# A decoder block on one core: the four attention projections as three products of float16 parts

## What was changed

Weights, context, x1T and oT are each kept as two float16 parts: the value (scaled for weights and context) rounded to float16, and the rest. A projection sums high x high, high x low and low x high. Weights and context are scaled by the inverse roots of their mean squares in the pass that makes the parts, and the scales are taken out again where the banks are read. ScalarE makes each high part and VectorE each low part. GpSimd no longer reorders weights, and VectorE instead of GpSimd makes the small tables of scales. The tables of order are new throughout.

```diff
-        w_k, w_v, w_q, w_o = (sb(f"w_{n}", [P, CT, D], F32) for n in "kvqo")
+        w_k, w_v, w_q, w_o = (sb(f"w_{n}", [P, 2, CT, D], F16) for n in "kvqo")
...
+            PRODUCTS = ((0, 0), (0, 1), (1, 0))
+
             def across_channels(g, name, w, xT):
                 take(g, ringA, name)
                 for e in range(2):
-                    for c in range(CT):
-                        ins = pe.matmul(bankA[ringA.slot(g, name)][:, e * T:(e + 1) * T], w[:, c, e * P:(e + 1) * P],
-                                        xT[:, c, :], start=c == 0, stop=c == CT - 1)
+                    for i, (c, (a, b)) in enumerate((c, ab) for c in range(CT) for ab in PRODUCTS):
+                        ins = pe.matmul(bankA[ringA.slot(g, name)][:, e * T:(e + 1) * T], w[:, a, c, e * P:(e + 1) * P],
+                                        xT[:, b, c, :], start=i == 0, stop=i == len(PRODUCTS) * CT - 1)
...
             def across_tokens(bank, xT, w):
                 for n in range(NT):
-                    for c in range(CT):
-                        ins = pe.matmul(bank[:, n * D:(n + 1) * D], xT[:, c, n * P:(n + 1) * P], w[:, c, :],
-                                        start=c == 0, stop=c == CT - 1)
+                    for i, (c, (a, b)) in enumerate((c, ab) for c in range(CT) for ab in PRODUCTS):
+                        ins = pe.matmul(bank[:, n * D:(n + 1) * D], xT[:, a, c, n * P:(n + 1) * P], w[:, b, c, :],
+                                        start=i == 0, stop=i == len(PRODUCTS) * CT - 1)
...
 # ScalarE
+            def context_first(g):
+                if g >= 2:
+                    act.wait_ge(*ringA.filled(g - 2, "kT"))
+                    act.wait_ge(*ringA.filled(g - 2, "v"))
+                act.wait_ge(*crs_s.at(g))
+                act.activation(cs[g % 2][:, 0], cT[g % 2][:, :, :], ACT.Copy, scale=crs[:, g, 1, 0:1]).then_inc(ch_s.sem, 1)
+            def first_weights(n, dst, raw):
+                act.wait_ge(wsc_s, 1)
+                i = "kqvo".index(n)
+                for c in range(CT):
+                    d, r = in_order(n, dst[:, 0, c, :], raw[:, c, :])
+                    ins = act.activation(d, r, ACT.Copy, scale=wsc[:, 0, i:i + 1])
+                ins.then_inc(wh_s[n], 1)
...
-                act.activation(flat(x1T), bankA[ringA.slot(g, "x1T")][:, :], ACT.Copy)\
-                   .then_inc(ringA.free_sem(g, "x1T"), 1)
+                act.activation(flat(x1s[:, 0]), bankA[ringA.slot(g, "x1T")][:, :], ACT.Copy).then_inc(x1h_s.sem, 1)
...
-                act.activation(flat(oT), bankA[ringA.slot(g, "oT")][:, :], ACT.Copy)\
-                   .then_inc(ringA.free_sem(g, "oT"), 1)
+                act.activation(flat(oTs[:, 0]), bankA[ringA.slot(g, "oT")][:, :], ACT.Copy).then_inc(oh_s.sem, 1)
...
 # VectorE
+            def context_second(g):
+                dve.wait_ge(*ch_s.at(g))
+                dve.scalar_tensor_tensor(cs[g % 2][:, 1], cT[g % 2][:, :, :], crs[:, g, 1, 0:1], cs[g % 2][:, 0],
+                                         ALU.mult, ALU.subtract).then_inc(cl_s.sem, 1)
+            def second_weights(n, dst, raw):
+                dve.wait_ge(wh_s[n], 1)
+                i = "kqvo".index(n)
+                for c in range(CT):
+                    (d, r), (h, _) = (in_order(n, dst[:, p, c, :], raw[:, c, :]) for p in (1, 0))
+                    for e in ((0, 1) if n in "kq" else (slice(None),)):
+                        ins = dve.scalar_tensor_tensor(d[:, e], r[:, e], wsc[:, 0, i:i + 1], h[:, e],
+                                                       ALU.mult, ALU.subtract)
+                ins.then_inc(wl_s[n], 1)
+            def x1T_(g):
+                dve.wait_ge(*x1h_s.at(g))
+                dve.tensor_tensor(flat(x1s[:, 1]), bankA[ringA.slot(g, "x1T")][:, :], flat(x1s[:, 0]), ALU.subtract)\
+                   .then_inc(ringA.free_sem(g, "x1T"), 1)
+            def oT_(g):
+                dve.wait_ge(*oh_s.at(g))
+                dve.tensor_tensor(flat(oTs[:, 1]), bankA[ringA.slot(g, "oT")][:, :], flat(oTs[:, 0]), ALU.subtract)\
+                   .then_inc(ringA.free_sem(g, "oT"), 1)
...
-                dve.tensor_tensor(flat(x2[g % 2]), bankA[ringA.slot(g, "wo")][:, :], flat(x1[g % 2]), ALU.add)\
-                   .then_inc(ringA.free_sem(g, "wo"), 1)
+                dve.scalar_tensor_tensor(flat(x2[g % 2]), bankA[ringA.slot(g, "wo")][:, :], oscale[:, g:g + 1],
+                                         flat(x1[g % 2]), ALU.mult, ALU.add).then_inc(ringA.free_sem(g, "wo"), 1)
```

More of the change, by code:

```diff
@@ L75 @@
[L75 to L80, removed]
@@ new lines @@
+        w:g1 A-25.646 P-123.184 | w:g2 V-105.365 A14.448 P-91.187 | w:gate V21.859 | w:down G18.109
+        w:bv P24.46 A29.015 | w:bias P33.829 V68.922 | w:h0 P67.868 | w:h1 P45.616 | w:h2 P41.912
+        w:h3 P76.431 | w:h4 P31.909 | w:h5 P102.694 | w:h6 P88.884 | w:h7 P60.66 | w:h8 P57.257
+        w:h9 P65.737 | w:h10 P113.369 | w:h11 P76.239 | w:h12 P73.38 | w:h13 P62.073 | w:h14 P85.581
+        w:h15 P88.56 | w:h16 P77.441 | w:h17 P57.812 | w:h18 P64.702 | w:h19 P102.96 | w:h20 P78.383
@@ new lines @@
+        w:h21 P37.061 | w:h22 P40.98 | w:h23 P69.69 | w:h24 P38.483 | w:h25 P47.255 | w:h26 P55.925
+        w:h27 P43.049 | w:h28 P51.635 | w:h29 P84.144 | w:h30 P47.162 | w:h31 P44.564
+        w:mask V33.762 S63.006 P42.336 | w:sgn V11.093 | w:k0 V44.53 | w:k2 V32.933 | w:k1.0 A39.026
+        w:k1.1 A39.083 | w:k1.2 A62.454 | w:k1.3 A87.905 | w:rope G14.001 P21.863 A24.653
+        w:bqk P29.444 A30.133 | w:sq A17.321 P27.821 V29.445 G22.462 | w:fl V33.742 | w:fb V68.303
+        w:bs A27.275 | w:tab V42.848 | w:wk A36.828 V43.641 | w:wq A46.561 V66.138
@@ new lines @@
+        w:wv A38.424 V37.349 | w:wo A31.013 V58.895""",
+    "recurrent": """
+        loadx S39.887 | scale A6.304 G3.879 V-2.101 | stat1 G13.382 | round V11.267
+        xqT P13.584 A14.893 | iv0 P18.183 A19.443 V21.356 | iv1 P23.276 A25.01 V25.849
+        a P16.165 A17.785 | aT P21.367 A24.979 | sq A25.494 | ivT P26.056 V30.654 | cum V32.346
+        recur V33.948 | rec P34.291 A37.703 V36.244 | max2 V38.523 | stat2 G45.55 | round2 V38.806
+        rqT P39.318 A45.43 | gate0 P40.983 A47.603 V47.039 | gate1 P42.343 A48.261 V47.407
+        stat3 G53.756 | round3 V48.591 | sqT P50.996 A54.007 | down P54.085 V55.972 | bn V57.077 G67.014
+        x1 V62.176""",
@@ L89 @@
     "keys": """
-        loadc S39.178 | kT P37.434 A40.219 | v P53.051 A54.66 | rotk G47.474 | kp A49.731 G58.291
-        kput S18.55 | kget S34.488""",
+        loadc S8.333 | kT P40.097 A43.281 | v P51.546 A52.956 | rotk G50.234 | kp A49.973 G59.859
+        kput S25.139 | kget S49.148""",
     "context": """
-        cn A16.553 P19.326 V21.848 G29.535 | cg G31.775""",
+        cn A17.026 P20.556 V22.485 G29.98 | cs A26.695 V28.36 | cg G41.162""",
     "queries": """
-        x1T P63.889 A66.442 | xb G90.868 | q P68.183 A68.734 | rotq G73.169 V70.323 | qa V71.594
@@ L96 @@
-        qp A76.099 V74.882 | qput S44.983 | qget S51.584""",
+        x1T P61.154 A63.367 V64.124 | xb G94.638 | q P65.455 A68.29 | rotq G75.078 V69.043 | qa V70.519
+        qp A73.128 V73.693 | qput S49.801 | qget S58.963""",
     "scores": """
-        score0 P88.33 V90.541 | score1 P90.299 V91.079 | score2 P90.72 V94.359 | score3 P92.926 V97.378
-        score4 P98.128 V100.433 | score5 P98.719 V100.508 | score6 P104.055 V106.054
-        score7 P104.082 V109.473 | max P112.282 A115.368 V115.2 | maxrow S84.953""",
+        score0 P88.994 V92.486 | score1 P90.08 V93.793 | score2 P92.136 V95.096 | score3 P93.693 V97.221
@@ L101 @@
+        score4 P100.1 V102.012 | score5 P100.41 V103.437 | score6 P104.903 V107.14
+        score7 P105.453 V109.778 | max P111.415 A111.993 V113.455 | maxrow S94.62""",
     "values": """
[L102 to L105, removed]
@@ L106 @@
-        bn2 V140.628 G146.459 | x2 V145.088""",
-    "network": """
[L108 to L115, removed]
+        exp0.0 P114.314 A119.228 | exp0.1 P114.359 A121.896 | pv0 P120.813 | exp1.0 P120.788 A122.915
@@ new lines @@
+        exp1.1 P121.013 A125.062 | pv1 P123.27 A128.527 | exp2.0 P121.059 A125.192
+        exp2.1 P123.351 A127.002 | pv2 P125.256 | exp3.0 P124.295 A127.635 | exp3.1 P125.222 A128.409
+        pv3 P129.378 A135.691 | oTok P132.294 V136.42 | oT P137.549 A138.411 V139.216
+        wo P139.405 V142.533 | bn2 V142.639 G147.525 | x2 V145.022""",
+    "network": """
+        x2T P144.926 A146.194 V147.773 | l0_0 P149.327 A151.523 V153.383
+        l0_1 P150.752 A152.418 V153.577 | l0_2 P153.299 A155.849 V157.054
+        l0_3 P153.42 A155.91 V157.174 | l1_0.0 P157.457 | l1_0.1 P157.763 | l1_0.2 P161.891
+        l1_0.3 P162.882 A166.881 V167.065 | l1_1.0 P162.012 | l1_1.1 P164.788 | l1_1.2 P165.025
+        l1_1.3 P165.902 A172.422 V171.76 | l1_2.0 P167.934 | l1_2.1 P170.158 | l1_2.2 P172.649
+        l1_2.3 P175.16 A182.662 V181.006 | l1_3.0 P179.03 | l1_3.1 P180.685 | l1_3.2 P186.479
```

(107 more changed lines are left out.)

100 lines of the change are left out of this document (34 added, 66 removed).

## What the kernel has to compute

```python
Q = (query @ Wq.T + bq)          # query: x after the first layer norm
K = (key @ Wk.T + bk)            # key and value: the context
V = (value @ Wv.T + bv)
Q, K = apply_rope(Q, cos_q, sin_q), apply_rope(K, cos_k, sin_k)
attn = softmax(mask(Q @ K.T * SCALE))        # per head
out = (attn @ V) @ Wo.T + bo
x = layernorm(x + out)
```

## Baseline

| | |
|---|---|
| median of 3 runs | 840.23 us (840.09 to 844.5) |
| profiled execution: time, span | 839.26 us, 837.5 us |
| TensorE busy | 776.1 us, 93% |
| VectorE busy | 612.0 us, 73% |
| ScalarE busy | 580.6 us, 69% |
| GpSimd busy | 311.1 us, 37% |
| chain that ended last | PE 82%, DVE 7%, ACT 4%, POOL 4%, issue 2% |

### One profiled run, no edit

One profiled execution on the slowest core, in us unless ns is written; L12 is line 12 of the kernel. 1 busy time (PEld: TensorE's weight loads), 2 busy tenths in 40 slices (PEclk: granted clock), 3 DMA queues, 4 the chain that ended last, 5 costly groups with the idle time before them and its releaser, 6 DMA issues.

```text
span 837.5 us, 18127 instructions
## 1 busy us (share of the span) xinstructions
PE 776.1 (93%) x6893; PEld 571.7 (68%) x6926; DVE 612.0 (73%) x1199; ACT 580.6 (69%) x960; POOL 311.1 (37%) x562
## 2 busy tenths in 40 slices
PE   1987668999999999999999999999999999999996
PEld 1544326686777868686867778686868677776675
DVE  5855777696968787887969697878878696957242
ACT  7755585859597777869595967778695959564622
POOL 6884334252515334253425153342524251430010
PEclk9999899999999999999999999999999999999999
DMA  9003011202020211112020202111120201020000
GB/s 304 14 22 111 14 33 31 61 14 78 24 80 14 71 33 46 58 38 65 15 78 27 78 14 71 33 46 58 42 62 15 77 27 52 14 65 14 13 2 26
DMA packets 53029, 40.69 MB, mean 49 GB/s; under 512 B 7344, under 2 KB 52432, under 8 KB 52944
## 3 DMA queue, kind: packets, MB, share of 16 engines
q1 hardware_dynamic: 52944, 39.53, 15.7%
HBM read 26.66 MB, written 12.59 MB: 47 GB/s over the span
## 4 chain that ended last, share of the span: by engine, by line
PE 82%; DVE 7%; ACT 4%; POOL 4%; issue 2%; ACTq 0%; POOLq 0%; DVEq 0%
PE bankC L1328 28%; PE bankA L1273 7%; PE bankC L1312 6%; PE bankC L1344 6%; PE bankA L1187 6%; PE bankA L1194 6%; PE bankA L1122 5%; PE slotB L1260 4%; PE bankA L1103 4%; PE slotB L1242 4%; DVE nmax L1634 2%; PE bankA L1113 2%; PE slotB L1284 2%; PE bankA L1159 1%; PE bankC L1360 1%
## 5 line engine op out<-in xcount | busy, mean ns | idle before, releaser
L1328 PE MATMUL bankC<-h0h,w 128*128 128x256 f16 x1024 | 233.1, 273 | 0.5 <-DVE h0l L1678 0.5
L1328 PE MATMUL bankC<-h0l,w 128*128 128x256 f16 x1024 | 232.3, 273 | 0.0
L1634 DVE TENSOR_REDUCE nmax<-slotB 128x4 f32<-128x1024 f32 x128 | 152.5, 1214 | 16.0 <-PE slotB L1242 14.5
L979 ACT ACTIVATE pr<-slotB,cscale 128x1024 f32<-128x1024 f32 x128 | 137.4, 1117 | 10.8 <-PE slotB L1260 10.3
L1328 PEld LDWEIGHTS bankC<-h0h,w 128*128 128x128 f16 x1024 | 100.0, 98 | 34.0 <-issue 19.3
L1328 PEld LDWEIGHTS bankC<-h0l,w 128*128 128x128 f16 x1024 | 100.3, 98 | 16.0
L1273 PE MATMUL bankA<-pr,v_aug 128*32 128x256 f32 x1024 | 69.4, 389 | 0.0
L758 POOL TENSOR_TENSOR qt<-qb,turn 128x256 f32<-128x256 f32 x32 | 22.7, 730 | 116.7 <-ACT qb L933 116.7
L1678 DVE SCALAR_TENSOR_TENSOR h0l<-bankC,h0h 128x512 f16<-128x512 f32 x64 | 43.6, 688 | 28.5 <-ACT h0h L1009 28.2
L1678 DVE SCALAR_TENSOR_TENSOR h1l<-bankC,h1h 128x512 f16<-128x512 f32 x64 | 43.4, 679 | 25.2 <-ACT h1h L1009 25.2
L1312 PE MATMUL bankC<-xh,w 128*128 128x256 f16 x256 | 58.5, 273 | 2.2 <-DVE h0l L1678 1.3
(11 more groups left out here) (251 smaller groups left out, 1763.6 us busy)
## 6 DMA issues: line engine op xcount, KB each, us to landing
x<-in_x SPq DMA_DIRECT2D x16, 256.0 KB, 3.0
cT<-in_ctxT SPq DMA_DIRECT2D x16, 256.0 KB, 3.0
scr<-kpart SPq DMA_DIRECT2D x16, 256.0 KB, 2.3
k_st<-scr SPq DMA_DIRECT2D x32, 128.0 KB
scr<-qpart SPq DMA_DIRECT2D x16, 256.0 KB, 2.4
q_st<-scr SPq DMA_DIRECT2D x32, 128.0 KB, 2.7
out<-x SPq DMA_DIRECT2D x16, 256.0 KB, 2.1
k_st<-scr SPq DMA_DIRECT2D x32, 64.0 KB
```

The costliest lines, as they stand in the source:

```text
L979: act.activation(pr[i % 2][:, c, :, :].rearrange("p h s -> p (h s)"), slotB[ringB.slot(g, name)][:, :], ACT.Exp, scale=cscale[:, g:g + 1])\
L1328: ins = pe.matmul(bankC[ringC.slot(g, name)][:, e * T:(e + 1) * T], w_1[:, i // 2, (2 * m + e) * P:(2 * m + e + 1) * P], (h0h, h0l)[i % 2] ...
L1634: dve.tensor_reduce(nmax[:, 0:H * NT].rearrange("p (a q b n) -> p q n a b", a=2, q=NHG, b=2)[:, hg, n], slotB[ringB.slot(g, name)][:, :].r ...
```

## Measured

The edit hardly moved the run time (-0.36%).

| | before | after |
|---|---|---|
| median of 11 runs each | 842.04 us (840.09 to 845.18) | 838.60 us (837.73 to 841.87) |
| ratio after to before | | 0.9964, 95% interval 0.9949 to 0.998 |
| profiled execution: time, span | 839.26 us, 837.5 us | 837.73 us, 835.9 us |
| TensorE busy, idle in the span | 776.1 us, 61.4 us | 760.5 us, 75.4 us |
| VectorE, ScalarE, GpSimd busy | 612.0, 580.6, 311.1 us | 648.2, 593.8, 320.9 us |

A forecast was written before the change was run, and what follows sets the result against it. The prediction took TensorE to bound the kernel, with batches pipelined at 46.00 us each. From 840 us it took 27 for shorter projections and added 5 for exposed passes and 3 for the start: 821 us, range 808 to 838.

The forecast's parts named there:

- What bounds the kernel: Between 80 and 760 us: TensorE, busy 654.55 of 680 us, sets the time; matmul columns saved are time saved if others keep up.
- The saving on TensorE: In the projections: 1.73 us becomes 1.31 us each, 1.7 us less per batch, 27 us over 16 batches.
- VectorE becomes 38 of about 44.3, so it still fits: Per batch: three added VectorE passes, 2 us in all, raise its busy time from 36 of 46 us without pacing the kernel.
- 5 us for what shows of the two passes: Between transpose and projection: added passes for x1T and oT, mostly covered by other matmuls, expose 0.3 us a batch.
- 3 us for the start: At the start: splitting weights on ScalarE and VectorE, after waiting for the norms of all four weights, adds 3 us.
- The rival: Steady batches: VectorE at 86% paces, maxima and new passes hold TensorE, 2.6 us a batch exposed; 855 us; slower: chance 0.10.

## Review

### Why the prediction was wrong

The forecast was 821 us with a range of 808 to 838; measured were 838.60 us, 0.36% (0.2 to 0.5) less than before. The direction was right, the size was not. In what follows, a "batch" is the mean distance of like passes of VectorE in twelve neighbouring batches of the steady part, and the "first batch" the time at which the first batch's last layer is taken up.

- **What bounds the kernel.** The forecast took TensorE, busy for 654.55 of 680 us, as the engine that sets the time, so that a column saved is time saved as long as the others keep up. This is the step that failed: it held before the change and no longer after it. A batch went from 45.89 to 45.08 us, 0.81 less, where four projections had become 1.69 us shorter. With the third product left out as well, which takes another 1.74 us from TensorE in every batch, a batch still took 45.04 us, and the kernel 837.09 us against 838.60. A second path from one batch to the next was as long: a stretch of ScalarE's list that ends in the exponentials (17 us), then 24 us of VectorE almost without gaps (score maxima, moments, gate maxima), then the first network layer (3.7 us), with no projection in it. **That path, 45.0 us a batch, is why only 0.81 of the 1.69 us came through in the steady part**, 9.7 us in twelve batches. Its pieces are read from the chain of waits; that it is there is what the dropped product shows.
- **The saving on TensorE** (0.42 us a projection, 27 us in all): the size was right. A projection went from 1.73 to 1.31 us, and the busy time of the four groups from 121.6 to 95.7 us, 25.9 less. TensorE's busy time fell by 15.6 only, as other groups took 10.3 longer, in part the filler matmuls of the start (31.0 to 34.4 us); its idle time rose by 14.0. Multiplying by 16 batches was too much also: from the thirteenth batch's last layer to the sixteenth's it took 95.4 us, as before (95.1).
- **"VectorE becomes 38 of about 44.3, so it still fits"**: VectorE's load is as forecast, 422.99 of 500 us between 200 and 700 us, 38.1 in 45.08 us. The conclusion was wrong. A share says nothing of the longest path through a fixed list. The added load is only part of that path: with VectorE's three passes over low parts (context, x1T, oT) cut to a column a batch took 44.97 us. With this cut and two products in place of three it took 44.61, 0.43 less than with two products alone (each from one profiled execution), so even then a batch did not come to 44.3.
- **5 us for what shows of the two passes** (the low parts of x1T and oT, 0.3 us a batch): the term named the wrong cause. In the 545 us between 190 and 735 us TensorE waited 0.4 us in all for the pass over oT and not visibly for the one over x1T. Its idle time did rise, from 0.35 to 0.89 us a batch (4.16 and 10.71 us in all), but mostly in short waits for others, 3.1 us of them for banks that ScalarE's exponentials free.
- **3 us for the start**: it was 7.9 (192.4 instead of 184.5 us). The forecast priced the split of the weights, and cutting their low parts to one column moved the first batch by 1.3 us only. 5.0 us of the delay were there when VectorE had written x1 (67.6 against 62.5 us), 1.8 of them in that pass itself, whose two halves took 2.57 us instead of 0.74 beside GpSimd's passes over the keys. With the old work in the new order that pass took 2.57 us too, so the new order has a part in it.
- **The new order** had no term at all. The work of before in the tables of after, with the context's load and the reordering of weights put in by hand, takes 854.06 us against 842.58 and 46.29 us a batch against 45.89. So this order costs the old work 11.5 us and the new work in it gains 15.5; the result is the difference. Some 4.4 of the 11.5 come, as an estimate, from the hand-set place of the context's load, behind which the store of the first batch's queries waits. How much of the rest the new work needs for itself stays open: the work of after in the order of before, with its new passes at places picked by hand, took 925.94 us, 40.5 us of which TensorE waited for one of these passes.
- **The rival** (VectorE paces, 855 us): half right in mechanism, as a path through VectorE and ScalarE did become as long as TensorE's, and wrong in size. It let the two new passes and the score maxima hold TensorE for 2.6 us a batch; in the steady part of 545 us TensorE waited 0.4 us for the passes and 0.7 for the maxima.

What exactly ScalarE's part of the path is worth isn't settled. Moving its pass over the context to GpSimd, where it takes 1.58 us instead of 0.72, made the kernel slower, 842.63 us, and changed places in the lists with it.

### What to carry to other kernels

Here one engine was busy for 96% of the time and two others for 74 and 78% in fixed lists, and cutting the first by a few per cent met a path through the others that was nearly as long. So before pricing a cut, follow the loop from one batch to the next through the second and third engine, and take the shorter of the two savings. A cut of the supposed pacer alone, here one line that drops a product, tells in one run whether it alone still is the pacer. A change of order is a change of its own: price the start apart from the steady part, by one landmark for each batch. And when old work is put into a new order, look whether a place set by hand holds something up before the difference is called the price of the order.

### What the runs showed of the hardware

Some of VectorE's passes with two inputs in SBUF took twice as long while GpSimd worked. The group of the line that makes the low parts of the weights, in the kernel after (duration ns min/median/max, first and last start):

```profile
L1518 DVE SCALAR_TENSOR_TENSOR w_k<-kt,wsc,w_k x4: 419/423/424, 46.9 to 48.0; 128x128 f16<-128x128 f32 x4
L1518 DVE SCALAR_TENSOR_TENSOR w_q<-qt,wsc,w_q x4: 409/816/1414, 67.5 to 70.3; 128x128 f16<-128x128 f32 x4
L1518 DVE SCALAR_TENSOR_TENSOR w_v<-x,wsc,w_v x2: 461/470/480, 40.2 to 40.5; 128x256 f16<-128x256 f32 x2
L1518 DVE SCALAR_TENSOR_TENSOR w_o<-x,wsc,w_o x2: 942/944/945, 57.8 to 58.7; 128x256 f16<-128x256 f32 x2
```

and GpSimd's timeline at these times:

```profile
41.30 1.01 POOL L647 TENSOR_TENSOR crs<-cms,roots 128x4 f32<-128x4 f32 x1 [7.48 <-DVE cms L1484]
...
57.29 2.04 POOL L732 TENSOR_TENSOR kt<-kb,turn 128x256 f32<-128x256 f32 x2
...
67.39 1.50 POOL L732 TENSOR_TENSOR kt<-kb,turn 128x256 f32<-128x256 f32 x2
```

The same form took 470 ns at 40.2 us, where GpSimd was idle (7.48 us up to 41.30), and 944 ns at 57.8 us, beside a product of two tensors there. The Trainium skill, "GPSIMD Engine Reference", section "Key points", says that GpSimd shares its SBUF interfaces with VectorE and that VectorE's instructions with two inputs in SBUF contend with it; these rows agree. On the path of the first batch the four pieces over the query weights took 3.15 us beside such products, where the four of the same form over the key weights took 1.43 us, with only passes of one column on GpSimd. The pass that writes x1, with one input tensor of 128x256, was slow beside GpSimd too: 1171 and 1476 ns for the two pieces of the first batch, where the median of all 64 is 403. No run took GpSimd's work away from these places, so the cause is read from the times alone.
